# Packing a two-layer graph network's edges to exact slots, with boundary units visited by both tiles

**Profiler page.** How to read it: one execution, slowest core, us unless ns; L and a number is a source line. 1 busy time by engine, 2 the same in 40 slices (tenths; PEclk the granted TensorE clock), 3 DMA queues, 4 the chain that set the end, 5 groups by cost and what they waited for, 6 DMA issues and landing times. The chain is left out here.

```text
span 7655.6 us, 117666 instructions
## 1 busy us (share of the span) xinstructions
PE 4684.6 (61%) x18699; PEld 3151.9 (41%) x18700; DVE 4150.2 (54%) x15842; ACT 958.2 (13%) x2748; POOL 5137.0 (67%) x5178
## 2 busy tenths in 40 slices
PE   0133333333333777777777777766888888888871
PEld 0011121121122454555454555434556566656551
DVE  7755555555553566666666666643433344434433
ACT  0000000000000122222222222210111111111110
POOL 0277777777775777677776776727777777777750
PEclk9999999999998788888888888878998999989995
DMA  1000000000002223233322322344444444444454
GB/s 49 5 9 10 9 9 9 9 9 9 9 9 74 54 60 59 54 59 58 58 58 57 57 56 57 56 63 107 111 109 110 109 109 109 109 109 109 109 81 137
DMA packets 365816, 467.84 MB, mean 61 GB/s; under 512 B 183582, under 2 KB 263844, under 8 KB 364968
## 3 DMA queue, kind: packets, MB, share of 16 engines
q0 software_dynamic: 193536, 300.01, 20.4%
q1 hardware_dynamic: 118444, 113.19, 4.9%
q10 hardware_dynamic: 53628, 52.77, 2.1%
HBM read 411.08 MB, written 54.51 MB: 61 GB/s over the span
## 5 line engine op out<-in xcount | busy, mean ns | idle before, releaser
L636 POOL DMA_INDIRECT ring<-tab,idx x3584 | 3616.8, 1009 | 1327.2 <-issue 1018.5
L469 POOL DMA_INDIRECT sorted<-rec,slot_at x1568 | 1501.8, 958 | 849.7 <-issue 537.8
L1110 PE MATMUL agg_ps<-msg,onehot 128*128 x3568 | 1198.7, 488 | 607.6 <-DVE msg L898 572.2
L1404 DVE TENSOR_SCALAR onehot<-niota,nrow,weight 128x128 f32<-128x128 f32 x1784 | 624.9, 367 | 1356.2 <-PE agg_ps L1515 1243.3
L1515 PE MATMUL agg_ps<-ring,onehot 128*128 x3568 | 1004.1, 432 | 442.8 <-SPq L1381 416.4
L1110 PEld LDWEIGHTS agg_ps<-msg,onehot 128*128 128x128 f32 x3568 | 779.3, 235 | 832.2 <-issue 711.8
L1515 PEld LDWEIGHTS agg_ps<-ring,onehot 128*128 128x128 f32 x3568 | 733.3, 213 | 700.8 <-issue 592.1
L572 PE MATMUL counts_ps<-onehot,not_before 128*128 128x101 bf16 x1568 | 386.9, 267 | 558.4 <-DVE slot_f L499 558.4
L484 DVE TENSOR_SCALAR onehot<-iota_f,rows 128x101 bf16<-128x101 f32 x1568 | 402.0, 282 | 468.0 <-PE counts_ps L572 371.4
L873 DVE TENSOR_TENSOR onehot<-niota,nrow 128x256 f32<-128x256 f32 x892 | 380.7, 427 | 448.9 <-PE agg_ps L1110 201.4
L898 DVE TENSOR_TENSOR msg<-ring,msg x446 | 547.0, 1226 | 119.3 <-ACT msg L1213 49.4
(11 more groups left out here) (262 smaller groups left out, 4937.2 us busy)
## 6 DMA issues: line engine op xcount, KB each, us to landing
chunk_rows<-chunk_row_numbers SPq DMA_DIRECT2D x113, 512.0 KB
ring<-tab,idx POOLq DMA_INDIRECT x3584
sorted<-rec,slot_at POOLq DMA_INDIRECT x1568, 2.1
xb<-in_x ACTq DMA_DIRECT2D x25, 512.0 KB
tab<-rows ACTq DMA_DIRECT2D x25, 512.0 KB, 3.0
base<-x ACTq DMA_DIRECT2D x25, 512.0 KB, 3.3
base<-base SPq DMA_DIRECT2D x25, 512.0 KB, 4.2
out_rows<-base ACTq DMA_DIRECT2D x25, 512.0 KB, 3.0
```

The costliest lines, as they stand in the source:

```text
L469: nc.gpsimd.indirect_dma_start(core.sorted, bass.IndirectOffsetOnAxis(ap=slot_at[:, s:s + 1], axis=0), rec[:, s, :], None).then_inc(scatte ...
L636: core.nc.gpsimd.indirect_dma_start(ring[:, slot, 0:width], None, table, bass.IndirectOffsetOnAxis(ap=idx[:, slot:slot + 1], axis=0))\
L1110: nc.tensor.matmul(out, onehot[:, c, :], msg[:, bass.ds(q % 2, 1), c, :].rearrange("p a m -> p (a m)"), start=place == "first" and c == 0, ...
L1404: dve.tensor_scalar(onehot[:, c, :], core.niota[:, :], core.nrow[:, bass.ds(q * CHUNKS + c, 1)], weight[:, bass.ds(q * CHUNKS + c, 1)], AL ...
```

**Old kernel.**

- time, median of 3 (lowest to highest): 7639.88 us (7638.08 to 7649.28)
- profiled execution: its time, its span: 7657.3 us, 7655.6 us
- sorting and tables, up to the first gather of a ring: 2420.5 us
- layer 0, first to last use of its ring (L888): 2426.8 to 5044.6 us
- layer 1, first to last aggregating matmul (L1515): 5138.8 to 7420.2 us
- mean granted TensorE clock: 0.899
- busy: PE, DVE, POOL, ACT: 4684.6, 4150.2, 5137.0, 958.2 us

**Reference program.**

```python
# layer 0 (x normalised; W_lin, att_w, emb_w are weights)
s_src, s_dst = h @ a_src.T, h @ a_dst.T                   # four heads
ev = exp(sigmoid(s_src[src] + s_dst[dst] + att_b))
heads = segment_sum(ev / denom[src] * h_em[dst], src)     # h_em has 64 columns
x = x + concat(heads);  x = x + experts_ffn(layernorm(x))
# layer 1
agg = segment_sum(edge_weight * feats[dst], src);  deg = segment_sum(edge_weight, src)
x = x + relu(agg / deg @ W.T + b)
x = x + ffn_for_the_6249_highest_scores(layernorm(x))
```

**Change tried.** A tile gets exactly as many slots as it has edges, and at least 2048; tiles follow each other without rounding, so that a unit can hold the end of one tile and the start of the next. Such a unit is gathered once and visited twice: as "last" of tile t and as "first" of t + 1. The stored row numbers are those modulo 256, and the one-hots compare with 0..127 for even and 128..255 for odd tiles, so that a visit takes only its own tile's edges. Every tile visits its units from the one it begins in to the one that the next tile begins in. In layer 0 the message and scores of a shared unit are computed once; its scores come from two transposed one-hots that accumulate. In layer 1 a unit has two chunks instead of four and the ring holds eight units instead of four (16 chunks both times); its slots are freed by VectorE, one visit later. Some constants move to a scope that ends after the sorting.

```diff
-MIN_UNITS = 4
-CHUNKS = 4
-UNIT = CHUNKS * P
-MAX_UNITS = E // UNIT + 1 + MIN_UNITS * (T - 1)
+MIN_SLOTS = 2048
+CHUNKS = (4, 2)
+RINGS = (8, 8)
+MAX_SLOTS = E + MIN_SLOTS * (T - 1)
-RING0, RING1 = 8, 4
...
             ch.step(dve.tensor_scalar(e.tmp, e.src, 7, None, ALU.logical_shift_right))
-            ch.link(dve.tensor_scalar(e.src, e.src, P - 1, None, ALU.bitwise_and))
+            ch.link(dve.tensor_scalar(e.src, e.src, 2 * P - 1, None, ALU.bitwise_and))
...
-            ch.link(dve.tensor_scalar(nunits[:, :], totals_ps[:, 0:T + 1], float(UNIT - 1), None, ALU.add))
-            ch.link(dve.tensor_copy(nunits_i[:, :], nunits[:, :]))
-            ch.link(dve.tensor_scalar(nunits_i[:, :], nunits_i[:, :], 9, None, ALU.logical_shift_right))
-            ch.link(dve.tensor_scalar(nunits[:, :], nunits_i[:, :], float(MIN_UNITS), None, ALU.max))
-            ch.step(dve.memset(first_unit[:, 0:1], 0.0))
-            ch.link(dve.tensor_tensor_scan(first_unit[:, 1:T + 1], nunits[:, 0:T], zeros[:, 0:T], 0.0, ALU.add, ALU.add))
-            ch.step(dve.tensor_scalar(core.base_f[:, :], first_unit[:, :], float(UNIT), None, ALU.mult))
...
+            ch.step(dve.memset(core.base_f[:, 0:1], 0.0))
+            ch.link(dve.tensor_tensor_scan(core.base_f[:, 1:T + 1], nslots[:, 0:T], zeros[:, 0:T], 0.0, ALU.add, ALU.add))
+            ch.link(dve.tensor_copy(start_i[:, :], core.base_f[:, :]))
+            for layer in range(2):
+                unit_bits = (CHUNKS[layer] * P).bit_length() - 1
+                ring_bits = RINGS[layer].bit_length() - 1
+                ch.link(dve.tensor_scalar(first_i[:, :], start_i[:, :], unit_bits, None, ALU.logical_shift_right))
+                ch.step(dve.tensor_copy(core.cuts[:, layer, :, 0], first_i[:, :]))
+                ch.step(dve.tensor_scalar(core.cuts[:, layer, 0:T, 1], first_i[:, 1:T + 1], -2.0, None, ALU.add))
+                ch.link(dve.tensor_scalar(count_i[:, :], first_i[:, T:T + 1], float(RINGS[layer] + 1 - layer), None, ALU.add))
+                ch.link(dve.tensor_scalar(core.rounds_i[:, layer:layer + 1], count_i[:, :], ring_bits, None, ALU.logical_shift_right))
+
...
-def over_slices(core, eng, unit, tile_end, slices, last_slices):
+def over_slices(core, eng, layer, visit, tile_end, slices, last_slices):
...
-            lo, late = tile_cuts(core, eng, t)
-            unit(lo, t, i, "first")
+            lo, early = tile_cuts(core, eng, layer, t)
+            visit(lo, t, i, "first")
             if not (first and i == 0):
...
                 slices[SLICES * i](s - 1)
-            with eng.Fori(lo + 1, late) as u:
-                unit(u, t, i, "inner")
+            with eng.Fori(lo + 1, early) as u:
+                visit(u, t, i, "inner")
             if not first:
                 slices[SLICES * i + 1](s - 1)
-            unit(late, t, i, "late")
-            unit(late + 1, t, i, "last")
+            visit(early, t, i, "early")
+            visit(early + 1, t, i, "late")
             if not first:
                 slices[SLICES * i + 2](s - 1)
+            visit(early + 2, t, i, "last")
 
     supertile(0, True)
     supertile(1, False)
     with eng.Fori(2, ST) as s:
         supertile(s, False)
-    tile_end(T - 1, QUAD - 1, ST - 1, last_unit(core, eng))
+    tile_end(T - 1, QUAD - 1, ST - 1, last_unit(core, eng, layer))
     for piece in slices:
         piece(ST - 1)
     for piece in last_slices:
...
-            def turned(q):
+            def turned(q, odd, both=False):
 
                 dve.wait_ge(rows_ready, q + 1)
                 dve.wait_ge(score_psum, q - 1 + AHEAD)
-                dve.tensor_scalar(onehot_t[:, bass.ds(q % 2, 1), :],
-                                  flat(chunk_rows[:, :, :])[:, bass.ds((q % (2 * ROWS_AT_ONCE)) * UNIT, UNIT)].unsqueeze(1),
-                                  core.nindex[:, :], None, ALU.is_equal).then_inc(onehot_t_ready, 1)
-
-            def onehots(q, half):
-
-                dve.wait_ge(agg_done, CHUNKS * q + (2 * half + 2 - CHUNKS) + AHEAD)
+                rows = flat(chunk_rows[:, :, :])[:, bass.ds((q % (2 * ROWS_AT_ONCE)) * UNIT, UNIT)]
+                if both:
+                    dve.tensor_scalar(onehot_t2[:, :], rows, core.nindex[:, 1 - odd:2 - odd], None, ALU.is_equal).then_inc(onehot_t2_ready, 1)
+                dve.tensor_scalar(onehot_t[:, bass.ds(q % 2, 1), :], rows.unsqueeze(1), core.nindex[:, odd:odd + 1], None,
+                                  ALU.is_equal).then_inc(onehot_t_ready, 1)
+
+            def onehots(q, v, odd, half):
+
+                dve.wait_ge(agg_done, CH * v + (2 * half + 2 - CH) + AHEAD)
                 dve.tensor_tensor(onehot[:, 2 * half:2 * half + 2, :],
-                                  core.niota[:, :].unsqueeze(1).broadcast_to([P, 2, P]),
-                                  core.nrow[:, bass.ds(q * CHUNKS + 2 * half, 2)].unsqueeze(2).broadcast_to([P, 2, P]), ALU.is_equal)\
+                                  core.niota[:, odd, :].unsqueeze(1).broadcast_to([P, 2, P]),
+                                  core.nrow[:, bass.ds(q * CH + 2 * half, 2)].unsqueeze(2).broadcast_to([P, 2, P]), ALU.is_equal)\
                     .then_inc(onehot_ready, 1)
 
...
+            def messages(q, v):
 
                 dve.wait_ge(weight_ready, q + 1 + AHEAD)
-                dve.wait_ge(agg_done, CHUNKS * q - CHUNKS + AHEAD)
+                if v is not None:
+                    dve.wait_ge(agg_done, CH * v - CH + AHEAD)
                 m = msg[:, bass.ds(q % 2, 1), :, :].rearrange("p a c m -> p (a c) m")
                 dve.tensor_tensor(m[:, :, 0:HEADS * HD].rearrange("p c (h d) -> p c h d", h=HEADS),
-                                  ring[:, bass.ds((q % RING0) * CHUNKS, CHUNKS), 0:HD].unsqueeze(2).broadcast_to([P, CHUNKS, HEADS, HD]),
-                                  m[:, :, HEADS * HD:MSG0].unsqueeze(3).broadcast_to([P, CHUNKS, HEADS, HD]), ALU.mult)\
+                                  ring[:, bass.ds((q % RING) * CH, CH), 0:HD].unsqueeze(2).broadcast_to([P, CH, HEADS, HD]),
+                                  m[:, :, HEADS * HD:MSG0].unsqueeze(3).broadcast_to([P, CH, HEADS, HD]), ALU.mult)\
                     .then_inc(msg_ready, 1)
-                scores(q + 1)
-                onehots(q, 1)
-                turned(q + 3)
-
-            dve.wait_ge(consts, 2)
-            for q in range(2):
-                turned(q)
+
+            def visit(q, t, i, place):
+                v = q + t
+                if place in ("first", "inner"):
+                    turned(q + 2, i % 2)
+                elif place == "early":
+                    turned(q + 2, i % 2, both=True)
+                elif place == "late":
+                    turned(q + 2, (i + 1) % 2)
+                onehots(q, v, i % 2, 0)
+                if place != "first":
+                    messages(q, v)
+                    scores(q + 1)
+                if CH > 2:
+                    onehots(q, v, i % 2, 1)
+
+            turned(0, 0)
...
-            def score(q, t):
+            def score(q, *tiles):
 
                 pe.wait_ge(onehot_t_ready, q + 1)
                 pe.wait_ge(summed, q - 1 + AHEAD)
-                for c in range(CHUNKS):
-                    last = nc.tensor.matmul(score_ps[:, bass.ds(q % 2, 1), c * SCORE:(c + 1) * SCORE].rearrange("p a h -> p (a h)"),
-                                            onehot_t[:, bass.ds(q % 2, 1), c * P:(c + 1) * P].rearrange("p a b -> p (a b)"),
-                                            core.s_src[:, bass.ds(t, 1), :].rearrange("p a b -> p (a b)"),
-                                            start=True, stop=True, skip_group_check=True)
+                if len(tiles) == 2:
+                    pe.wait_ge(onehot_t2_ready, tiles[1])
+                for c in range(CH):
+                    here = slice(c * P, (c + 1) * P)
+                    for n, t in enumerate(tiles):
+                        a = onehot_t2[:, here] if n else onehot_t[:, bass.ds(q % 2, 1), here].rearrange("p a b -> p (a b)")
+                        last = nc.tensor.matmul(score_ps[:, bass.ds(q % 2, 1), c * SCORE:(c + 1) * SCORE].rearrange("p a h -> p (a h)"), a,
+                                                core.s_src[:, bass.ds(t, 1), :].rearrange("p a b -> p (a b)"),
+                                                start=n == 0, stop=n == len(tiles) - 1, skip_group_check=True)
                 last.then_inc(score_psum, 1)
 
-            def unit(q, t, i, place):
-                score(q + 2, t + 1 if place in ("late", "last") else t)
+            def visit(q, t, i, place):
+                v = q + t
+                if place != "last":
+                    score(q + 2, *{"first": (t,), "inner": (t,), "early": (t, t + 1), "late": (t + 1,)}[place])
                 out = agg_ps[:, i % 2, 0:MSG0]
                 if place == "first" and not (isinstance(t, int) and t < 2):
                     pe.wait_ge(agg_copied, t - 1)
                 pe.wait_ge(msg_ready, q + 1 + AHEAD)
```

(135 more changed lines are left out.)

87 lines of the change are left out of this document (43 added, 44 removed).

**Estimate beforehand.** GpSimd's gathers were taken to bound layer 1, the loop of VectorE and TensorE layer 0. From 7640 us, 180 (layer 1), 10 (layer 0) and 5 (slot array) were taken off: 7445 us, 7330 to 7570 in 8 cases of 10.

**Outcome.** New time over old: 0.9651, so faster.

The changed kernel took 7380.25 us (median of 4, 7355.8 to 7401.89) against 7644.58 us (7638.08 to 7657.75): a ratio of 0.9651, interval 0.9612 to 0.969, so 264 us or 3.5% less. The forecast was 7445 us. The profiled execution took 7364.9 us with a span of 7363.2 us, near the lowest of the four; that of the kernel before, 7657.3 us, was at the upper end of its own.

The account below looks back on a forecast made before the run.

Parts of the forecast that it names:

- the rest of the kernel: Outside the two layers' loops: a slightly smaller padded slot array gives about 5 us.
- Counts: Both layers: 1632 gathers in layer 0, 1616 in layer 1, out of 1792 each; some 503 visits and about 1814 chunks.
- What paces each layer: Layer 1 waits for GpSimd's gathers, 1.27 us each; in layer 0 the loop of VectorE and TensorE sets the pace.
- Layer 0's term: Layer 0: 43 fewer messages save VectorE about 85 us, second visits take some 80 back; 10 us gained.
- Layer 1's term: Layer 1: 176 fewer gathers at 1.27 us are 223 us, of which four fifths, 180 us, are taken.
- counter-case: Layer 0 adds 153 us plus about 1 us per tile, layer 1's gain is lost: near 7700 us; slower 0.09.

**Why the prediction was right in total, and which step missed.**

The change made the kernel 264 us faster, 7380 against 7645 us; forecast were 7445 us and a range of 7330 to 7570. Direction and total hold, but the sum was put together wrongly: in the two traces, which lie 292 us apart, layer 1 was to give 180 us and gave 146, layer 0 was to give 10 and gave 130, the rest of the kernel 5 and gave 16. That the total came within 65 us is in part luck, as the 34 us too many of layer 1 stood against the 120 too few of layer 0. The 16 us can't be told from scatter: the rest of the span, much the same work in every kernel, took 2740 to 2777 us, and the three kernels with the same layer 0 took 2484.9 to 2496.6 us in it.

**Counts: right.** Packing was to bring 1632 and 1616 gathers, 503 visits in layer 0 and about 1814 chunks in layer 1. The profile shows 3248 gathers in all, 2012 chunks (503 visits of four) and 1814.

**What paces each layer: right.** The prediction read layer 1 as bound by GpSimd's gathers and layer 0 by the loop of VectorE and TensorE. With 154 gathers put back into layer 0 of the changed kernel, into a spare tile, it grew by 22 us only; with 203 put back into layer 1 it grew by 184 us. In the kernel before, VectorE waited only 68.3 us for landed rows in all of layer 0.

**Layer 0's term: the step that failed.** The prediction costed a saved unit by VectorE's busy time for its messages and scores, 2 us, so that 43 units gave 85 us, and let the second visits take 80 back. But in a loop in which each engine waits for the other, a unit that is gone takes most of its period along, waits included. With the kernel before cut to exactly four units per tile, which leaves some edges out and needs no second visits, layer 0 took 2385.5 us instead of 2616.5: 231 us for 46 units, 5.02 us each, of an average period of 5.87. So the 42 units that the change in fact saved are worth 211 us and not 85; that is the term that was mis-sized. Of the 130 us measured net this leaves 81 us that the second visits cost, 0.8 us for each of 99, a third of their 2.4 us of TensorE work. That the forecast took 80 back is luck: it counted VectorE's busy time for one-hots.

Two things in the traces go with the low price of the visits. A unit's second visit finds its messages made, and TensorE's wait for messages is 255.2 us in the changed kernel against 510.8 without second visits and 572.2 before. Of that, 154.5 us came back as a wait for transposed one-hots, which the change builds one unit later than before; no run undid this alone, so the 81 us hold its price too. And the granted TensorE clock (a mean of its two levels, 1.2 and 2.4 GHz) of layer 0 was 0.89 with second visits, 0.83 without and before, so that a chunk took 1223.1 / 2012 = 0.61 us instead of 1198.7 / 1784 = 0.67. The Trainium skill, in "TensorE: Matmul & The Clock Gate", Part 1, states that the slow clock is the default state and that activity releases it; the trace agrees, the clock rose from 0.83 to 0.89 where TensorE's idle share of layer 0 fell from 632 of 2618 us to 482 of 2488. No run held the clock fixed, so how the low price divides between filled waits and clock stays open.

**Layer 1's term: right mechanism, but too large.** Packing alone, with units of four chunks as before, brought layer 1 from 2281.4 to 2068.2 us, 213 of the 223 us that the fewer gathers were put at. The smaller units then took 67 us back: with them the kernel took 7380 us, without them 7314. The prediction named later freed slots and a nearly full TensorE for the fifth that it took off, and in its counter-case loops that run twice as often; it didn't name the one-hot tile. That tile has as many buffers as a unit has chunks, two instead of four. VectorE and TensorE then take turns, and a chunk costs TensorE 0.708 us (busy time plus wait for one-hots) instead of 0.537 in the packed kernel with four-chunk units and four buffers. Halving the buffers alone, in the kernel with four units per tile, brought it from 0.574 to 0.714 and cost no time, as TensorE's wait for landed rows gave way (307.0 to 100.4 us). In the packed kernel with four-chunk units it brought it to 0.791, cost 375 us and made the kernel slower than the one before, 7691 against 7648 us. So two buffers are more than enough to explain the 67 us. Small units with four buffers were not run, and what the small units do besides stays open.

**The counter-case**, slower through second visits in layer 0 and more frequent loops in layer 1, got neither: the visits cost 81 us of the 153 and more that it gave them, and layer 1 kept 146 us of its gain. Its end near 7700 us is also not the sum of its own terms: 7640 with 153 for the aggregation and some 100 for the tiles' boundaries are 7893, less 85 for the saved messages some 7810.

The main cause of the 264 us is therefore the packing: fewer gathers in layer 1 (213 us of the layer with units of four chunks) and fewer turns of the loop in layer 0 (5.02 us per saved unit in the run without second visits, 130 us net in the changed kernel). The kernel with packing alone took 7314 us, 324 less than the kernel before measured beside it (7638); the smaller units are a loss of 67 us within the change.

**What to carry to other kernels.**

Cost a saved iteration of a loop of waiting engines by its period in the trace (here it gave 5.02 of 5.87 us), not by one engine's busy time (2 us); cost an added one by what it adds beyond the waits that it fills. When a unit of work is made smaller, look at every buffer whose depth is tied to its size: going from four one-hot buffers to two was free where TensorE had 307 us of another wait to give, and cost 375 us where it had 181. Test the parts of a combined change one by one, since a part that loses hides in a total that gains.

**What the runs showed of the hardware.**

- Isolated pairs of chunks cost TensorE more than the wait itself: in layer 1 of the packed kernel with four-chunk units the busy time per chunk was 0.511 us with four one-hot buffers (1027.9 / 2012) and 0.620 with two (1246.8 / 2012) at nearly the same granted clock of the stretch, 0.96 and 0.95. Records overlap: their median is 0.38 us, yet 14 in a row took 3.31 us and four alone 1.13, so the last one of each group adds its full length.
- The 154 gathers added to layer 0 of the changed kernel at some 1.25 us each (0.95 busy, 0.30 issue) cost 22 us together. The Trainium skill, "Perfetto Trace Analysis", DMA Instruction — SWDGE (GPSIMD), says that the profiled end of such an instruction is the end of descriptor generation and not of the data's movement. In this case's traces the gathers indeed count by their number on POOL, while the DMA engines had a mean share of 0.44 or less in both layers. The trace agrees on the end too: where the page of a profile gives the landing, it came 2.7 us after the issue of a ring gather (median, in the changed kernel with gathers added), against 0.95 us of busy time:

```profile
ring<-tab,idx POOLq DMA_INDIRECT x3248, 2.7
```
